# Cross-attention and a routed expert layer on one core: attention in steps of four heads, one norm pass, expert weight halves on VectorE

## The chip, the cores and the metric

The kernel runs on one core of a Trainium2 chip. The metric is the device time of one execution in microseconds (us); lower is better. Engines are named as in the profile: PE is TensorE (matmuls), PEld its weight loads, DVE is VectorE, ACT is ScalarE, POOL is GpSimd, SP issues DMA transfers.

## The reference

Eight batches of 256 rows of 256 numbers each, with a context of the same shape. First a gated cross-attention with 16 heads of 64 on a twice normalised input, then an expert layer in which each row goes to the one expert of four with the largest router value.

```python
xn = layernorm(layernorm_plain(x), gamma, beta)
q = (xn @ w_q).reshape(B, 256, 16, 64)
k, v = split(ctx @ w_kv)                      # each (B, 256, 16, 64)
attn = softmax(einsum('bqhd,bkhd->bhqk', q * 64 ** -0.5, k))
x = x + tanh(gate) * (einsum('bhqk,bkhd->bqhd', attn, v).reshape(B, 256, 1024) @ w_out + b_out)

n = layernorm_plain(x)
top = argmax(n @ Wr + br)                     # one expert of four for each row
x = x + (relu(n @ We1[top] + be1[top]) @ We2[top] + be2[top])
```

Both plain layernorms have no scale and no shift and an epsilon of 1e-5.

## The kernel before

Every large product is made in three products of rounded operands: a number is split into a high half (ScalarE's copy) and a low half (the difference, made by VectorE or POOL), and TensorE computes high x high, low x high and high x low. The helper `three` (L1148 to L1150) issues them, so its lines stand for Q/K, V, output and expert products alike; the operands' names tell them apart (`xt` is the normalised input, `ct` the context, `wo` the output weights, `h1t` the hidden layer).

The attention goes batch by batch and, in a batch, through eight pairs of heads. In a pair's step TensorE transposes the softmaxed scores of one pair (`transpose_p`, L1198), computes the scores of the next pair (L1186), does one of the batch's small jobs, multiplies the transposed scores with V (`attend`, L1210) and projects Q and K of the pair three steps on (`project_qk`). The jobs are the transposes of the next batch's context and input (`pc`, `px`, L1174), four quarter projections of V (`v1a` to `v0b`), two output projections (`out0`, `out1`) of the batch before, and the transposes, router and rank (`tf`, `lg`, `rk`) of the batch before for the expert layer. All jobs share one PSUM bank, and each waits until the job before it is evacuated (`m_done`, `m_free`); Q/K have two banks of their own, the scores two, the transposed scores two, the attend one.

Between scores and transposes stands the softmax of a head: VectorE's maximum (L846), ScalarE's exponential with its sum (L635), VectorE's reciprocal (L853), POOL's normalisation (L494). ScalarE also evacuates the transposes (L643) and makes the high halves of Q/K and of the attend's output (L628, L649), VectorE their low halves (L840, L859) and most job evacuations. Batches 1 to 6 run in a loop of two per turn; batches 0 and 7 are written out.

The input's two norms are two passes on VectorE (`norm_a`, `norm_b`, `norm_c`), each with moments, a reciprocal root from POOL and a scaling.

After the last batch comes a tail that is one chain: residual (L835), norm, transposes, router (L1232), choice of the expert (L886 to L898), rank of each row among its expert's rows (L1240), its place, the rows sent to memory by POOL's indirect DMA (`send`, L464), and a plan on VectorE (L1035 to L1059) that says for 19 tiles of 128 rows which expert and which rows they have. SP loads the rows of a tile (`load_rows`, L407), and the expert layer runs over the 19 tiles, in a loop of two tiles per turn with the ends written out. Its weights need halves too: 32 pieces of 512 columns (16 of w1, 16 of w2). Of these POOL makes 17 (`ffn_lo`, L550) and VectorE 15 (L1012). The first down product waits for all w2 halves.

Engines run their own instructions in the order written here and wait on semaphores; the order of the code is the order of the work.

Of the kernel before, what the change touches and what calls it, by code (L numbers as in the profile page):

```python
# [14 lines left out]
H, DH = 16, 64  # L15
# [13 lines left out]
AHEAD = 4  # L29
# [9 lines left out]
def attention_and_routed_ffn(nc, x, ctx, gamma, beta, w_q, w_kv, w_out, b_out, gate,  # L39
# [3 lines left out]
    with es:  # L43
# [42 lines left out]
        pt_sb = a_sb("pt_sb", [P, 2 * TB * S])  # L86
# [101 lines left out]
        qk_done, qk_hi, qk_lo = sem("qk_done"), sem("qk_hi"), sem("qk_lo")  # L188
# [5 lines left out]
        m_done, m_free = sem("m_done"), sem("m_free")  # L194

# [38 lines left out]
        BEFORE = ("px", "pc", "v0a", "v0b")  # L234
        FIRST = ("pc", "px", "v1a", "v1b", "v0a", "v0b")
        JOBS = ("pc", "out0", "out1", "px", "v1a", "v1b", "tf", "v0a", "lg", "v0b", "rk")
        LAST = ("out0", "out1", "v1a", "v1b", "tf", "lg", "rk")
        AFTER = ("out0", "out1", "tf", "lg", "rk")

        def job(b, name):  # L240

            if isinstance(b, int):
                lists = [BEFORE, FIRST] + [JOBS] * (B - 2) + [LAST, AFTER]
                return sum(len(l) for l in lists[:b + 1]) + lists[b + 1].index(name)
            return len(BEFORE) + len(FIRST) + len(JOBS) * (b - 1) + JOBS.index(name)

# [25 lines left out]
        FCH_DVE = 7  # L272
        FCH_POOL = 8
# [31 lines left out]
        def batches(eng_body, eng):  # L305


            eng_body(0, 0, 0)
            with eng.Fori(0, (B - 2) // 2) as i:
                eng_body(2 * i + 1, 1, i)  # L310
                eng_body(2 * i + 2, 0, i + 1)
            eng_body(B - 1, 1, (B - 1) // 2)

        def is_first(b):
            return isinstance(b, int) and b == 0

        def is_last(b):
            return isinstance(b, int) and b == B - 1

        def expert_tiles(step, eng):  # L320


            step(0, 0, 0, False)
            step(1, 1, 0, False)
            with eng.Fori(1, NG // 2 - 1) as i:
                step(2 * i, 0, i, False)
                step(2 * i + 1, 1, i, False)
            assert NG % 2
            for n in range(NG - 3, NG):
                step(n, n % 2, n // 2, n == NG - 1)  # L330
# [3 lines left out]
        def _(sp):  # L334
# [34 lines left out]
            def body(b, p, b_half):  # L369
                if not (isinstance(b, int) and b >= B - 2):  # L370

                    sp.wait_ge(m_done, job(b, "pc") + 1)
                    nb = b + 2
                    src = ctx[nb] if isinstance(b, int) else ctx[bass.ds(nb, 1)].rearrange("o r d -> (o r) d")
                    sp.dma_start(c_in[:, :].rearrange("p (t d) -> p t d", d=D),
                                 src.rearrange("(t p) d -> p t d", p=P)).then_inc(c_sem, 16)


            body(0, 0, 0)
            with sp.Fori(0, (B - 2) // 2 - 1) as i:  # L380
                body(2 * i + 1, 1, i)
                body(2 * i + 2, 0, i + 1)
            for b in range(B - 3, B):
                body(b, b % 2, b // 2)
# [19 lines left out]
            def load_rows(n, par):  # L404
                row = sp.value_load(g_r[0:1, n:n + 1] if isinstance(n, int) else g_r[0:1, bass.ds(n, 1)],
                                    min_val=0, max_val=ROWS - P)
                sp.dma_start(xg[:, par * RW:(par + 1) * RW], rows_dram[bass.ds(row, P), :]).then_inc(xg_in[par], 16)  # L407
# [6 lines left out]
            with sp.Fori(0, NG // 2 - 1) as i:  # L414
                for par in range(2):
                    n = 2 * i + par
                    sp.wait_ge(xfg_done, n + 1)
                    sp.wait_ge(idx_done, n + 1)
                    load_rows(n + 2, par)
            sp.wait_ge(xfg_done, NG - 2)  # L420
            sp.wait_ge(idx_done, NG - 2)
            load_rows(NG - 1, 0)
# [5 lines left out]
        def _(pool):  # L428
# [23 lines left out]
            def make_empty_row():  # L452

                pool.wait_ge(m_done, job(B - 2, "px") + 1)
                link2(g.memset(empty[:, :], 0.0))
# [3 lines left out]
            def send(b, p, b_half):  # L459

                wait(pool, pos_done, b + 1)
# [6 lines left out]

            def rstd_step(src, tmp, dst, ready, value, done):

                wait(pool, ready, value)
                link2(g.tensor_tensor(tmp[:, :], src[:, 1:2 * TB:2], eps_c[:, :], ALU.add))
                g.tensor_tensor(dst[:, :], tmp[:, :], mhalf_c[:, :], ALU.pow).then_inc(done, 1)

            def add_b_out(b):
# [3 lines left out]
                xb = x_all[:, b * n:b * n + n] if isinstance(b, int) else x_all[:, bass.ds(b * n, n)]  # L479
# [3 lines left out]
            def b_out_gated():  # L483
# [3 lines left out]
                link2(g.tensor_scalar(bo_b[:, :], bo_b[:, :], tanh_c[:, 0:1], None, ALU.mult))  # L487

            def normalise(u, par, j):
                pool.wait_ge(inv_done, 2 * u + j + 1)  # L490
                slot = 2 * par + j
                pv = p_sb[:, slot * TB * S:(slot + 1) * TB * S].rearrange("p (t k) -> p t k", t=TB)
                rs = inv_sum[:, slot * TB:(slot + 1) * TB].unsqueeze(2).broadcast_to((P, TB, S))
                g.tensor_tensor(pv, pv, rs, ALU.mult).then_inc(norm_done, 1)  # L494


            chain = {"base": count[0], "n": 0}
            PER_BATCH = 3

            def link2(ins):  # L500
                chain["n"] += 1
                ins.then_inc(pool_chain, 1)
                pool.wait_ge(pool_chain, chain["base"] + chain["n"])

            pool.wait_ge(consts_set, 1)
            rstd_step(mv, var_e, rstd, var_done, 1, rstd_done)
            rstd_step(mv, var_e, rstd, var_done, 2, rstd_done)
# [9 lines left out]
            base0 = chain["base"] + chain["n"]  # L517

            for j in range(2):
                normalise(0, 0, j)  # L520

            def body(b, p, b_half):
                first, last = is_first(b), is_last(b)
                chain["base"], chain["n"] = base0 if first else base0 + 2 + PER_BATCH * (b - 1), 0
                u0 = 8 * b
                for hp in range(HP):
                    if hp == 1 and not last:
                        rstd_step(mv, var_e, rstd, var_done, 2 * b + 3, rstd_done)
                    if not (last and hp == HP - 1):
                        for j in range(2):  # L530
                            normalise(u0 + hp + 1, (hp + 1) % 2, j)
                    if hp == 1 and not last:
                        rstd_step(mv, var_e, rstd, var_done, 2 * b + 4, rstd_done)
                    if hp == 2 and not first:
# [896 lines left out]
```

## Time and profile before

| | |
|---|---|
| median of three runs | 604.07 us (600.55 to 604.35) |
| profiled execution | 605.1 us |
| its span in the trace | 603.4 us |
| mean granted TensorE clock | 0.959 |
| busy share PE / PEld / DVE / ACT / POOL | 90 / 76 / 65 / 51 / 42% |

The span runs from the first to the last instruction of the execution; what lies around it is 1.7 us. All times inside the kernel are counted from the span's start.

### The profile page before, as it was taken

How to read it: one execution, taken by the hardware profiler on the slowest of the kernel's cores; microseconds unless marked ns; L12 is line 12 of the kernel's file. 1: busy time of each engine (PE TensorE's matmuls, PEld its weight loads, DVE VectorE, ACT ScalarE, POOL GpSimd, SP SyncE). 2: the span in 40 equal slices, each digit the busy share in tenths (PEclk: the TensorE clock that was granted, in tenths of full speed). 3: DMA queues.
4: the chain of work that ended last, by engine and by line, in shares of the span. 5: the costliest groups of instructions: out<-in, count | busy, mean ns of one | idle time of the engine just before them, and what ended most of it. 6: DMA issues, size and time to landing. Idle time of an engine off the chain costs nothing.

```text
span 603.4 us, 13331 instructions
## 1 busy us (share of the span) xinstructions
PE 546.0 (90%) x4202; PEld 456.8 (76%) x4203; DVE 389.9 (65%) x933; ACT 305.7 (51%) x891; POOL 250.4 (42%) x302
## 2 busy tenths in 40 slices
PE   1979999999999999999999999997721999999995
PEld 0867787888778778877877887885621898889995
DVE  5666577578577767856766776566388755555452
ACT  3756675575665666657566656657740111121111
POOL 2573444354345336344443633536465122232222
PEclk9979999999999999999999999999855899999999
DMA  8502510010010001001000000125621011111100
GB/s 288 182 11 71 168 62 1 1 38 2 1 37 2 1 0 37 1 1 38 1 1 1 19 1 1 46 106 196 228 68 27 18 37 44 35 37 35 44 18 16
DMA packets 19744, 28.95 MB, mean 48 GB/s; under 512 B 2287, under 2 KB 15984, under 8 KB 19568
## 3 DMA queue, kind: packets, MB, share of 16 engines
q1 hardware_dynamic: 12672, 14.09, 7.3%
q10 hardware_dynamic: 5344, 9.96, 4.7%
q0 software_dynamic: 1680, 4.22, 2.0%
q8 instruction: 35, 0.57, 0.4%
q14 instruction: 13, 0.11, 0.1%
HBM read 22.06 MB, written 6.60 MB: 47 GB/s over the span
## 4 chain that ended last, share of the span: by engine, by line
PE 86%; DVE 7%; ACT 2%; issue 2%; POOL 1%; DMA 1%; POOLq 0%; SPq 0%; DVEq 0%; ACTq 0%
PE bank L1148 19%; PE bank L1149 16%; PE bank L1150 16%; PE bank L1210 10%; PE bank L1186 9%; PE bank L1198 9%; PE bank L1365 3%; PE bank L1174 2%; DVE g_ex L1049 2%; PE bank L1232 1%; ACT p_sb L635 1%; DMA w_lo<-in_w_q 1%; POOL w_lo L511 1%; PE bank L1345 1%; DVE neg_max L846 1%
## 5 line engine op out<-in xcount | busy, mean ns | idle before, releaser
L494 POOL TENSOR_TENSOR p_sb<-p_sb,inv_sum 128x512 f32<-128x512 f32 x128 | 131.0, 1044 | 169.9 <-DVE inv_sum L853 169.6
L635 ACT ACTIVATE p_sb<-bank,neg_max 128x256 f32<-128x256 f32 x256 | 117.9, 473 | 30.4 <-DVE neg_max L846 30.2
L643 ACT ACTIVATE pt_sb<-bank 128x512 f32<-128x512 f32 x128 | 69.7, 597 | 105.0 <-PE bank L1198 104.3
L846 DVE TENSOR_REDUCE neg_max<-bank 128x2 f32<-128x512 f32 x128 | 82.4, 686 | 56.7 <-PE bank L1186 56.7
L1210 PE MATMUL bank<-pt_sb,v_sb 128*64 128x256 f32 x512 | 71.2, 400 | 4.3 <-DVE o_lo L859 3.6
L739 ACT ACTIVATE h1t_hi<-bank 128x512 fp32r<-128x512 f32 x38 | 20.7, 596 | 103.0 <-PE bank L1365 103.0
L1198 PE MATMUL bank<-ident,p_sb 128*128 128x128 f32 x512 | 67.7, 276 | 0.0
L1198 PEld LDWEIGHTS bank<-ident,p_sb 128*128 128x128 f32 x512 | 58.8, 143 | 1.1 <-issue 1.1
L598 POOL DMA_INDIRECT out_x<-y_sb,idx x19 | 19.1, 1004 | 85.9 <-DVE y_sb L1107 85.9
L1210 PEld LDWEIGHTS bank<-pt_sb,v_sb 128*64 128x64 f32 x512 | 31.9, 138 | 28.6 <-issue 15.0
L635 ACT ACTIVATION_READ_ACCUMULATOR p_sb<-bank,neg_max 128x1 f32 x256 | 51.9, 203 | 0.0
L840 DVE TENSOR_TENSOR qk_lo_sb<-bank,qk_hi_sb 128x512 fp32r<-128x512 f32 x64 | 43.5, 679 | 2.1 <-ACT qk_hi_sb L628 2.1
L1148 PE MATMUL bank<-xt_hi,w_hi 128*128 128x256 f32 x128 | 42.5, 332 | 1.7 <-DVE ct_lo L821 1.5
L1148 PE MATMUL bank<-w_hi,h1t_hi 128*128 x152 | 42.2, 277 | 1.1 <-DVE h1t_lo L1091 1.1
L1186 PE MATMUL bank<-qk_hi_sb 64*128 64x256 f32 x256 | 42.6, 329 | 0.3 <-ACT p_sb L635 0.3
L1149 PE MATMUL bank<-w_lo,h1t_hi 128*128 x152 | 42.0, 276 | 0.0
L1150 PE MATMUL bank<-w_hi,h1t_lo 128*128 x152 | 42.0, 276 | 0.0
L1148 PEld LDWEIGHTS bank<-xt_hi,w_hi 128*128 128x128 f32 x128 | 24.7, 193 | 22.6 <-issue 21.5
L628 ACT ACTIVATE qk_hi_sb<-bank 128x512 fp32r<-128x512 f32 x64 | 38.7, 605 | 1.9 <-PE bank L1150 1.9
L1148 PE MATMUL bank<-wo_hi,o_hi 128*128 128x256 f32 x128 | 38.5, 301 | 0.0
L1150 PE MATMUL bank<-ct_hi,w_lo 128*128 128x256 f32 x128 | 36.7, 287 | 0.0
L1149 PE MATMUL bank<-ct_lo,w_hi 128*128 128x256 f32 x128 | 36.7, 287 | 0.0
(148 smaller groups left out, 1443.6 us busy)
## 6 DMA issues: line engine op xcount, KB each, us to landing
w_lo<-in_we ACTq DMA_DIRECT2D x4, 1024.0 KB, 4.8
w_lo<-in_we ACTq DMA_DIRECT2D x1, 4096.0 KB, 13.5
xg<-expert_rows SPq DMA_DIRECT2D x19, 129.5 KB, 2.0
c_in<-in_ctx SPq DMA_DIRECT2D x8, 256.0 KB
expert_rows<-xn SPq DMA_DIRECT2D x5, 388.5 KB, 3.2
x_all<-in_x SPq DMA_DIRECT2D x1, 1792.0 KB, 10.7
x_all<-in_be ACTq DMA_DIRECT2D x1, 1536.0 KB, 6.2
w_lo<-in_w_q SPq DMA_DIRECT2D x2, 512.0 KB, 6.5
```

The costliest lines, as they stand in the source:

```text
L494: g.tensor_tensor(pv, pv, rs, ALU.mult).then_inc(norm_done, 1)
L628: a.activation(qk_pair(qk_hi_sb, slot), qk_ps[slot % 2][:, :], ACT.Copy).then_inc(qk_hi, 1)
L635: last = a.activation(p_sb[:, (slot * TB + t) * S:(slot * TB + t + 1) * S], s_ps[j][:, t * S:(t + 1) * S], ACT.Exp, bias=neg_max[:, slot * ...
L643: a.activation(pt_sb[:, j * TB * S:(j + 1) * TB * S], t_ps[j][:, :], ACT.Copy).then_inc(pt_done, 1)
L840: v.tensor_tensor(qk_pair(qk_lo_sb, slot), qk_ps[slot % 2][:, :], qk_pair(qk_hi_sb, slot).bitcast(F32), ALU.subtract).then_inc(qk_lo, 1)
L846: v.tensor_reduce(neg_max[:, slot * TB:(slot + 1) * TB], s_ps[j][:, :].rearrange("p (t k) -> p t k", t=TB), AX.X, ALU.max, negate=True).th ...
L1148: mm(outp, lh, rh, start=first and k == 0, stop=False)
L1149: mm(outp, lh, rl, start=False, stop=False)
L1150: last = mm(outp, ll, rh, start=False, stop=final and k == n - 1)
L1186: last = mm(s_ps[j][:, t * S:(t + 1) * S], q_of(qw, slot, j, t), k_of(kw, slot, j), start=(n == 0), stop=(n == 2))
L1198: last = nc.tensor.transpose(t_ps[j][:, kt * S + t * P:kt * S + (t + 1) * P], p_sb[:, c:c + P], ident[:, :])
L1210: last = mm(o_ps[half(j), 0:S], v_sb[:, c:c + DH], pt_sb[:, (j * TB + kt) * S:(j * TB + kt + 1) * S], start=(kt == 0), stop=(kt == TB - 1))
```

## The change

The attention runs in 32 steps of four heads, all written out. Scores take four PSUM banks, transposed scores two, and the attend shares a bank with the first of these. Two banks are left; Q/K projections and all other jobs take them in turn, and a job waits until the one two before it is evacuated (`bank_of`, `m_free, jb - 1`). In each step VectorE's maxima, reciprocals and evacuations stand ahead of its small jobs (norm, expert norm, places). POOL does the four normalisations of a step in a row. The rank and places of a batch come one batch later. The two plain norms become one pass with a factor from POOL (`twice_rstd`). All 32 low halves of the expert weights are made by VectorE. The expert tiles are written out.

```diff
-        s_ps = banks[0:2]
-        t_ps = banks[2:4]
+        s_ps = banks[0:4]
+        t_ps = banks[4:6]
         o_ps = banks[4]
-        qk_ps = banks[5:7]
-        m_ps = banks[7]
-        out_ps = (m_ps, qk_ps[0])
+        m_ps = banks[6:8]
...
+        JOBS = ("qa0", "out0", "qb0", "pc", "rk0", "qa1", "out1", "qb1", "px", "qa2", "v1a", "qb2", "v1b", "tf",
+                "qa3", "v0a", "qb3", "v0b", "lg")
...
+            def twice_rstd(value):
+
+                pool.wait_ge(var_done, value)
+                link(g.tensor_scalar(var_e[:, :], mv[:, 1:2 * TB:2], 1.0 + EPS, EPS * EPS, ALU.mult, ALU.add))
+                g.tensor_tensor(rstd[:, :], var_e[:, :], mhalf_c[:, :], ALU.pow).then_inc(rstd_done, 1)
...
+            def body(b, gq, p, n, first, last):
+                exponentials(n, 0)
+                exponentials(n, 1)
+                if n > 0:
+                    out_high(n - 1)
+                exponentials(n, 2)
+                exponentials(n, 3)
...
+                    qk_high(n + 1, 0)
+                evacuate_pt(n, 0)
+                evacuate_pt(n, 1)
...
+                    qk_high(n + 1, 1)
...
+                evacuate_pt(n, 2)
+                evacuate_pt(n, 3)
...
-            rest = FCH - FCH_DVE
+            w1_low(0, 2)
+            dve.wait_ge(rk6_done, 1)
+            link(v.tensor_copy(rkc[:, :], s_ps[0][:, 0:2 * TB * E]))
+            places(B - 2)
...
+            w1_low(11, FCH)
...
+            w2_low(0, 2)
             xg_low(0, 0)
             xg_low(1, 1)
             ex = expert_of(0)
-            for c in range(2, 4):
-                ffn_lo(w2_lo, w2_hi, c, f2_hi_done, f2_lo_done)
+            w2_low(2, 6)
             h_bias(0, 0, ex, 0)
-            for c in range(4, FCH - FCH_POOL):
-                ffn_lo(w2_lo, w2_hi, c, f2_hi_done, f2_lo_done)
+            w2_low(6, 9)
             h_bias(0, 0, ex, 1)
+            w2_low(9, FCH)
...
-                wait(pe, qk_lo, u - 1)
-                bank = qk_ps[hp % 2]
+                jb, hp, par = qk_job(n, k), 2 * (n % 4) + k, n // 4 % 2
+                wait(pe, m_free, jb - 1)
+                bank = bank_of(jb)
...
+                if gq == 0 and b >= 2:
+                    pe.wait_ge(m_free, job(b, "rk0") - 1)
+                    rank(b - 2, bank_of(job(b, "rk0"))).then_inc(m_done, 1)
```

On TensorE the end of a step looks like this. Before, in one pair's step of the last batch, a V projection stands between the scores (L1186) and the attend (L1210):

```order
L1186 MATMUL bank<-qk_hi_sb,qk_lo_sb 128x256 x2
L1186 MATMUL bank<-qk_hi_sb 128x256 x2
L1186 MATMUL bank<-qk_lo_sb,qk_hi_sb 128x256 x2
L1186 MATMUL bank<-qk_hi_sb,qk_lo_sb 128x256 x2
L1148 MATMUL bank<-w_hi,ct_hi 128x512
L1149 MATMUL bank<-w_lo,ct_hi 128x512
L1150 MATMUL bank<-w_hi,ct_lo 128x512
L1148 MATMUL bank<-w_hi,ct_hi 128x512
L1149 MATMUL bank<-w_lo,ct_hi 128x512
L1150 MATMUL bank<-w_hi,ct_lo 128x512
L1210 MATMUL bank<-pt_sb,v_sb 64x256 x4
```

After, the scores of four heads (L1125) run on, the attend of four heads (L1152) follows at once, and then the first Q/K projection of the next step (L1086):

```order
L1125 MATMUL bank<-qk_hi_sb,qk_lo_sb 128x256 x2
L1125 MATMUL bank<-qk_hi_sb 128x256 x2
L1125 MATMUL bank<-qk_lo_sb,qk_hi_sb 128x256 x2
L1125 MATMUL bank<-qk_hi_sb,qk_lo_sb 128x256 x2
L1152 MATMUL bank<-pt_sb,v_sb 64x256 x8
L1086 MATMUL bank<-xt_hi,w_hi 128x256
```

The kinds of work are the same; fewer changes from one kind to another are left.

On VectorE before, a pair's step in the last batch, with evacuations of V (L827) and of the expert layer's transposed input (L882):

```order
L859 TENSOR_TENSOR o_lo<-bank,o_hi 128x256
L846 TENSOR_REDUCE neg_max<-bank 128x2 x2
L840 TENSOR_TENSOR qk_lo_sb<-bank,qk_hi_sb 128x512
L853 RECIPROCAL inv_sum<-row_sum 128x2
L827 COPY v_sb<-bank 128x512
L853 RECIPROCAL inv_sum<-row_sum 128x2
L882 COPY xt_f<-bank 128x512
```

After, the third step of a batch, with the expert norm's scaling (L712) and the low half of the next batch's input (L744) in it:

```order
L775 TENSOR_REDUCE neg_max<-bank 128x2 x3
L781 RECIPROCAL inv_sum<-row_sum 128x2
L775 TENSOR_REDUCE neg_max<-bank 128x2
L781 RECIPROCAL inv_sum<-row_sum 128x2
L788 TENSOR_TENSOR o_lo<-bank,o_hi 128x512
L781 RECIPROCAL inv_sum<-row_sum 128x2 x2
L770 TENSOR_TENSOR qk_lo_sb<-bank,qk_hi_sb 128x512
L755 COPY v_sb<-bank 128x512
L712 TENSOR_SCALAR xf<-stage,mv,rstd 128x256 x2
L770 TENSOR_TENSOR qk_lo_sb<-bank,qk_hi_sb 128x512
L744 TENSOR_TENSOR xt_lo<-xt_f,xt_hi 128x512
L755 COPY v_sb<-bank 128x512
```

The job's evacuation now comes before the norm's scaling, which stands between two low halves.

On POOL, the end of the attention before, where halves of the expert weights (L550) stand around the norm's root and the sends (L464):

```order
L494 TENSOR_TENSOR p_sb<-p_sb,inv_sum 128x512 x2
L550 TENSOR_TENSOR w_lo<-w_lo,w_hi 128x512 x7
L472 TENSOR_TENSOR var_e<-mv,eps_c 128x2
L473 TENSOR_TENSOR rstd<-var_e,mhalf_c 128x2
L561 MEMSET ones_e 128x4
L562 IOTA g_io 128x19
L563 IOTA reg 128x4
L550 TENSOR_TENSOR w_lo<-w_lo,w_hi 128x512 x2
L464 DMA expert_rows<-stage,pos_i 9088x259 x4
L550 TENSOR_TENSOR w_lo<-w_lo,w_hi 128x512 x8
```

After, none of these halves is left there:

```order
L474 TENSOR_TENSOR p_sb<-p_sb,inv_sum 128x512 x4
L439 DMA expert_rows<-stage,pos_i 9088x259 x2
L453 TENSOR_TENSOR var_e<-mv,eps_c 128x2
L454 TENSOR_TENSOR rstd<-var_e,mhalf_c 128x2
L511 MEMSET ones_e 128x4
L512 IOTA g_io 128x19
L513 IOTA reg 128x4
L439 DMA expert_rows<-stage,pos_i 9088x259 x4
```

They stand on VectorE (`w1_low`, `w2_low` in the diff): 11 of w1 around the tail's chain, 5 behind the plan, and 16 of w2 among the first tiles' work.

## Rows read from the trace of the kernel before

**Rows 1.** Page: busy us (share of the span) and instructions of each engine.

```profile
PE 546.0 (90%) x4202; PEld 456.8 (76%) x4203; DVE 389.9 (65%) x933; ACT 305.7 (51%) x891; POOL 250.4 (42%) x302
```

**Rows 2.** Table by stretch: A:B, length, busy PE, PEld, DVE, ACT, POOL, PEclk, DMA, GB/s.

```profile
227.00:275.00 48.00, 48.00 (x399) 39.33 (x399) 34.23 (x88) 29.80 (x91) 20.85 (x24) 1.00 0.03 12
419.00:434.00 15.00, 12.95 (x76) 10.75 (x76) 5.42 (x17) 8.60 (x18) 9.20 (x8) 0.77 0.78 275
```

**Rows 3.** Timeline of the tail: start, duration, engine, line, operation, [idle before, releaser].

```profile
433.56 0.88 DVE L835 SCALAR_TENSOR_TENSOR stage<-bank,tanh_c,x_all 128x256 f32<-128x256 f32 x2 [0.72 <-PE bank L1150]
...
448.75 0.96 POOL L464 DMA_INDIRECT expert_rows<-stage,pos_i  x1 [0.30 <-issue]
...
460.58 3.09 DVE L1012 TENSOR_TENSOR w_lo<-w_lo,w_hi 128x512 fp32r<-128x512 f32 x5
...
464.65 1.09 PE L1345 MATMUL bank<-ident,xfg 128*128 128x128 f32 x4 [19.32 <-DVE xfg L1100]
...
475.75 0.28 PE L1148 MATMUL bank<-w_hi,h1t_hi 128*128 x1
```

**Rows 4.** Timeline, TensorE: the first V matmul, then batch marks (context transposes, L1174).

```profile
22.40 0.50 PE L1148 MATMUL bank<-w_hi,ct_hi 128*128 128x512 f32 x1
...
73.74 0.49 PE L1174 MATMUL bank<-ident,c_in 128*128 128x128 f32 x3
...
176.09 0.66 PE L1174 MATMUL bank<-ident,c_in 128*128 128x128 f32 x4 [1.49 <-issue]
...
278.02 0.65 PE L1174 MATMUL bank<-ident,c_in 128*128 128x128 f32 x4 [1.00 <-issue]
```

**Rows 5.** Timeline, TensorE, 202 to 207 us: one pair's step.

```profile
202.23 1.03 PE L1198 MATMUL bank<-ident,p_sb 128*128 128x128 f32 x8
203.20 0.38 PE L1186 MATMUL bank<-qk_hi_sb 64*128 64x256 f32 x2
...
204.10 0.50 PE L1148 MATMUL bank<-w_hi,ct_hi 128*128 128x512 f32 x1
...
205.70 1.08 PE L1210 MATMUL bank<-pt_sb,v_sb 128*64 128x256 f32 x8
206.71 0.39 PE L1148 MATMUL bank<-xt_hi,w_hi 128*128 128x256 f32 x1
```

**Rows 6.** Timeline of the other engines in the same step: the softmax.

```profile
204.20 1.29 DVE L846 TENSOR_REDUCE neg_max<-bank 128x2 f32<-128x512 f32 x2 [0.58 <-PE bank L1186]
...
204.93 0.48 ACT L635 ACTIVATE p_sb<-bank,neg_max 128x256 f32<-128x256 f32 x1 [0.49 <-DVE neg_max L846]
...
205.84 0.47 ACT L635 ACTIVATE p_sb<-bank,neg_max 128x256 f32<-128x256 f32 x1
...
206.24 1.04 POOL L494 TENSOR_TENSOR p_sb<-p_sb,inv_sum 128x512 f32<-128x512 f32 x1 [3.92 <-DVE inv_sum L853]
```

**Rows 7.** Timeline, TensorE: two long waits in the attention.

```profile
39.60 1.98 PE L1210 MATMUL bank<-pt_sb,v_sb 128*64 128x256 f32 x8 [3.17 <-DVE o_lo L859]
...
420.90 0.56 PE L1240 MATMUL bank<-hot,upper 128*128 128x8 f32 x2 [2.70 <-DVE hot L898]
```

**Rows 8.** Timeline: VectorE's choice and plan, and POOL's weight halves.

```profile
220.66 0.95 DVE L896 TENSOR_TENSOR score<-eq,e_w 128x8 f32<-128x8 f32 x1
...
449.21 10.36 DVE L1049 TENSOR_TENSOR g_ex<-g_ge 128x19 f32<-128x19 f32 x1
459.49 0.17 DVE L1050 SCALAR_TENSOR_TENSOR g_row<-g_io,g_sk 128x19 f32<-128x19 f32 x1
...
449.74 9.79 POOL L550 TENSOR_TENSOR w_lo<-w_lo,w_hi 128x512 fp32r<-128x512 f32 x8
```

**Rows 9.** Timeline, TensorE: hidden-layer transposes (L1365) of three expert tiles.

```profile
560.96 1.04 PE L1365 MATMUL bank<-ident,h 128*128 128x128 f32 x8
...
567.82 1.04 PE L1365 MATMUL bank<-ident,h 128*128 128x128 f32 x8
...
574.44 1.04 PE L1365 MATMUL bank<-ident,h 128*128 128x128 f32 x8
```

More of the change, by code:

```diff
@@ L303, in half, with quads @@
             return slice(DH * j, DH * j + DH)
[L305 to L318, printed above, removed]
-        def expert_tiles(step, eng):
[L323 to L329, printed above, removed]
+        def quads(eng_body):
+            for b in range(B):
+                for g in range(4):
+                    eng_body(b, g, b % 2, 4 * b + g, b == 0, b == B - 1)
+        def expert_tiles(step, eng):
+            for n in range(NG):
                 step(n, n % 2, n // 2, n == NG - 1)
@@ L367, in _ @@
                          ctx[1].rearrange("(t p) d -> p t d", p=P)).then_inc(c_sem, 16)
[L369 to L384, printed above, removed]
+            for b in range(B - 2):
+                sp.wait_ge(m_done, job(b, "pc") + 1)
+                sp.dma_start(c_in[:, :].rearrange("p (t d) -> p t d", d=D),
+                             ctx[b + 2].rearrange("(t p) d -> p t d", p=P)).then_inc(c_sem, 16)
             def pad(first_row, rows):
@@ L413, in _ @@
             load_rows(1, 1)
[L414 to L422, printed above, removed]
+            for n in range(NG - 2):
+                sp.wait_ge(xfg_done, n + 1)
+                sp.wait_ge(idx_done, n + 1)
+                load_rows(n + 2, n % 2)
             for n in range(2):
@@ L721, in _ @@
+            for c in range(6, FCH):
                 ffn_hi(w1_hi, w1_raw, c, f1_hi_done)
@@ L740, in step @@
                                  ACT.Relu).then_inc(h1t_hi_done, 1)
[L741 removed]
+                if n + 2 < NG:
                     xg_evacuate(n + 2, par)
@@ new lines, in body @@
+                if gq == 3 and not last:
+                    project_v(job(b, "v0b"), 0, 1, 1 - p)
+                    if not first:
+                        router(b)
+                transpose_p(n, 2)
+                transpose_p(n, 3)
+                if more:
+                    scores(n + 1, 0)
+                    scores(n + 1, 1)
+                else:
+                    pe.wait_ge(m_free, job(B, "out0"))
+                    project_out_pairs(job(B, "out0"), 0, 1, 0, HP - 4)
+                    rank(B - 2, s_ps[0]).then_inc(rk6_done, 1)
@@ L1390, in step @@
             def step(n, par, n_half, last):
-                other_block = par == 0 and not isinstance(n, int) or isinstance(n, int) and n == NG - 3
-                this = None if other_block else expert["next"]
+                this = expert["next"]
                 if not last:
@@ L1397, in step @@
                 hidden_t(n, par)
-                if not (last or isinstance(n, int) and n + 2 >= NG):
+                if n + 2 < NG:
                     x_in_tile(n + 2, par)
```

714 lines of the change are left out of this document (323 added, 391 removed).

## The prediction

> **What bounds the kernel now.** The page's busy shares come first: TensorE works 90% of the span, the others 76% or less, VectorE 65% [rows 1]. The table by stretch then says that this share is an average over unlike stages. In 227 to 275 us, inside the attention, TensorE is busy 48.00 of 48 us at granted clock 1.00 [rows 2]; in 419 to 434 us it is busy 12.95 of 15 at 0.77. From the end of attention (VectorE's residual at 433.56) to the first expert transpose (464.65) it waits, the last 19.32 us in one piece [rows 3]. So there are three questions: how much TensorE work a batch holds, what the tail waits for, and what the experts gain. The marks of a batch (the transposes of its context) lie on average (278.02 − 73.74)/4 = 51.07 us apart; without the "issue" idle of 1.49 and 1.00 that stands ahead of two of them, where a loop goes back, it is 50.45 [rows 4].
>
> **Attention, TensorE's own work.** The timeline of one pair [rows 5] prices the pieces by distance from start to start: eight transposes 0.97 (202.23 to 203.20), a pair's scores 0.90, six V matmuls ahead of the attend 1.60 (204.10 to 205.70), eight attend matmuls 1.01. A 128 to 256 wide matmul in a run of its kind takes 0.97/8 = 0.12, a 512 wide one 0.24 (204.10, 204.44 and so on); what is over falls where the array's shape changes (128 rows, 64 rows, 64 columns): the six pairs of scores would take 0.71 in a run, six V matmuls 1.42, so each change costs 0.1 to 0.2. A pair is 0.97 + 0.90 + 0.18 + 1.01 = 3.06, two are 6.12. The new step does the four heads as transposes 2 x 0.97, scores 12 x 0.118 + 0.1 = 1.52, 0.09 to the attend, attend 16 x 0.118 + 0.07 = 1.96: 5.51. It saves 0.61 a step, 2.4 a batch; projections and jobs are the same matmuls. Own work of a batch: 50.45 − 2.45 = **48.0 us**.
>
> **Attention, the new waits.** The price list of the softmax is [rows 6]: a maximum 0.61 to 0.65, an exponential with its sum 0.91 a head (204.93 to 205.84), a normalisation 1.04 on POOL; a 512-wide low half 0.62 (3.09/5 [rows 3]). I put a step together from these, with 0 at its first score. TensorE: scores to 1.52, attend of the step before to 3.57, first Q/K to 5.1, job one, two transposes, second Q/K, job two, two transposes. VectorE takes the first maximum at 1.0; ScalarE the exponentials from 1.7 to 3.5 and, after the output half, from 4.3 to 6.1; POOL's four normalisations end at 4.1, 5.1, 6.6 and 7.6. With an output projection (24 x 0.118 = 2.84) the first transposes come at 7.9, with V (1.41) at 6.5, so the chain is early by 2.8 or 1.4 us; the third normalisation is early by over 3. What waits is the projection bank. There are two in turn for all jobs, and a job waits until the one two before it is evacuated. Low half 0 is out at 7.4, 1.5 ahead of the second Q/K behind an output job; behind V at about the same time. In the first step of a batch the rank follows four short transposes and waits for low half 1; its projection ends at 10.4, high and low half take 0.6 each, so it is ready at some 11.85, with TensorE there at 10.8: **1.05 us**. In the second step VectorE's norm, affine and moments end 1.0 us late, which the third step meets at its second Q/K: **0.7**. The last gives **0.25**. A batch is 48.0 + 2.0 = **50.0 us** against 51.07. These waits are not in any row of before: below, nothing (all hidden); above, 2.70, the longest wait of this kind that the trace has (the rank behind the choice [rows 7]), at each of the three. I take my construction, as it is made of rows for each piece.
>
> By place: the first batch gains 2.1. V starts at 22.4 as before [rows 4]; two V, two Q/K and the first step's four chains bring the second step's first score to about 36.1, and steps of 8.97, 11.35 and 11.35 (there is no output job yet) end at 67.8; before's mark at 73.74 has 3.9 us more of TensorE work done (two Q/K projections 3.0, a score pair 0.9, an attend 1.0, less one transpose set 1.0), so the comparison is 67.8 + 3.9 = 71.7. Batch 1, which has no rank, takes 48.4, against 51.0: 2.6. Batches 2 to 6: 5 x 1.1 = 5.5. The last batch gains 2.4 of shape changes, 0.6 of back edge and most of the slow piece of 419 to 434 us: there the rank waits 2.70 for the choice [rows 7] and the clock falls; the change takes this rank a batch later, behind the last transposes. I take 4.6 (bounds 2.4 and 6). Sum **14.8**.
>
> **Edits at no cost.** One norm pass in place of two takes two moments and two scalings off VectorE in a batch; TensorE is the busy one [rows 2], so nothing comes of it but a shorter job queue, already counted. SP's context load and POOL's send wait a job later or earlier, with a step of some 12 us in between; if the send's cover goes, the residual two batches on waits, for about two sends of 0.96 [rows 3]. ScalarE's four we1 loads now sit in one place of batch 1: issue only.
>
> **The tail.** VectorE's g_ex takes 10.36 us where its neighbour in the plan takes 0.17, and it starts as eight low halves run on POOL, 9.79 us, and ends with them [rows 8]. The change takes all 17 halves off POOL, so the stall goes, 10.2, and two halves that VectorE made inside the tail's norm move behind it, 2 x 0.62: the plan is 11.4 earlier. What is late next is the rows: POOL's last send (448.75, 0.96 long [rows 3]) must land before SP may load the first tile, and it moves by the 1.2 alone. From its end to the present end of the plan (460.58) lie 10.9; less the landing, plus the 1.2, the load moves by about 10.8. But VectorE now makes 16 w2 halves in place of 8 before the first down product: 0.62 each, with 7 of them after the second bias. Of 10.8 thus 8 x 0.62 = 5.0 is paid, less 1.1 that lies under the landing: the first down product (475.75 now [rows 3]) comes **6.9** earlier beside the 14.8. Bounds: 10.8 if the halves lie under waits, 0.9 if all 16 (9.9) stand on the path. After the 19 us of idling TensorE starts the experts at half clock (four transposes take 1.09 there [rows 3], eight 1.03 in the attention [rows 5]), and it will again; a second gap while the halves are made may add some: one attend of eight is 1.98 at the half and 1.08 at the full clock [rows 5, 7], so 0.9 lost for each us of work; I put 1.5 (0 to 2.5).
>
> The shared rows bear on a rule: two engines do not share the pair of ports here, one waits the whole run of the other out. The Trainium skill, SBUF — State Buffer, section on the two separate sides, calls the pair VectorE shares with GpSimd an exclusive lock, and lets a VectorE instruction with two SBUF inputs contend with a GpSimd operation that reads SBUF. It agrees with g_ex; by it the plan's stall goes as above, but it speaks against four normalisations in a row: by it alone the time is that of the third rival, by my timetable 583.
>
> **Experts.** An expert tile is 6.62 within an iteration and 6.86 across a back edge (560.96, 567.82, 574.44 [rows 9]). Seven edges x 0.25 and the uneven first turns: **2.1** (0 if straight code is fetched as slowly as a loop's).
>
> **Sum.** −14.8 − 6.9 + 1.5 − 2.1 = −22.3. The profiled execution took 605.1 (span 603.4), the median is 604.07 and I hold the sum against the first: 605.1 − 22.3 = **583 us**. Median to median it would be 582; the difference is below the 1% (6 us) that a measurement of this kernel can tell from no change.
>
> **Rivals.** (1) *The waits are all hidden.* VectorE's order, evictions ahead of small jobs, does what the names say; then 2.0 x 6 batches = 12 us more come: 571, with part of the expert costs 575. For: VectorE is busy 34 of 48 us [rows 2]. Against: two banks only. Chance 0.15.
> (2) *The halves eat the plan.* All 16 halves, meant for an engine with time, lie on the path to the first down product: the tail gives 0.9 and not 6.9 (6 us), and with the clock at its 2.5 and not 1.5: 583 + 6 + 1 = 590. For: 15 of them follow the plan's last half with nothing between but small work. Against: TensorE has two up products to do meanwhile. Chance 0.15.
> (3) *The port makes VectorE the bound.* A small VectorE operation with two SBUF operands waits for the end of POOL's run: the choice's score took 0.95 where the next operation of its kind in the plan takes 0.17 [rows 8]. With four in a row it can wait up to 4.1. Three places in a batch (norm, FFN norm, places) with most of a run: 0.6 a step x 28 = 17 us: 600. For: g_ex [rows 8]. Against: by my timetable POOL's run ends at 7.6, before these jobs, which stand behind job one's eviction at 8 or later. Chance 0.1. Beside: the Trainium skill's page SBUF — State Buffer, section Who interferes with whom, says that the issue order, not the shape, decides who blocks; if VectorE is first, POOL waits and its slack covers that.
> (4) *Slower: the rank's wait drops the clock.* The trace has a gap of 1.49 without a drop [rows 4] and gaps of 2.70 and 3.17 with one [rows 7]. If the wait at the rank (1.05) grows past about 2.7, by a low half that ScalarE or VectorE makes 1.7 later, each of batches 2 to 7 pays 1.65 and then about 2.5 of half clock: 6 x 4.15 = 25: 583 + 25 = 608; where the third step's wait grows as well (2.0 and 2.5 more) in one batch of three, 617. I give it 612. Chance 0.1. It decides from a wait between 1.5 and 2.7.
> (5) *Straight code fetches slowly.* Then TensorE shows "issue" gaps in every step and there is no gain from the edges: +3 to +8, 590. Chance 0.05; the back edge is the only place with such gaps now.
>
> My own case has 0.45 (577 to 589). Faster by over 1% (under 598): my case, 1, 2, 5 and a part of 3, 0.84; within 1% (598 to 610): the rest of 3 and over half of 4, 0.1; slower (over 610): 0.06, the upper side of 4. The range of 8 in 10 leaves out 4's upper half and the best case of 1 with a tail that is free: 569 to 605.
>
> **What would show it.** Right: 24 score and 16 attend matmuls back to back; context marks 50.0 apart from batch 2 on; a gap of about 1 us at the rank and 0.7 in the third step; g_ex at 0.2; the last residual at about 419; the first down product at 454; expert tiles at 6.62 throughout. Wrong: a granted clock below 1 in the attention, TensorE waits at the four transposes (chain) and not at the banks, or a down product later than 460.

## The result and the profile after

The changed kernel takes 586.12 us (median of four runs, 584.98 to 587.47), the kernel before 603.97 in the same comparison: a ratio of 0.971, with a 95% interval of 0.969 to 0.974. 583 was forecast, within 569 to 605. The profiled execution took 587.47 us with a span of 585.7, so 17.7 us of span are gone.

The page's busy line (busy us, share, instructions), which answers to [rows 1]:

```profile
PE 526.2 (90%) x4202; PEld 457.0 (78%) x4202; DVE 360.2 (61%) x869; ACT 302.0 (52%) x859; POOL 221.0 (38%) x268
```

TensorE does the same 4202 matmuls in 20 us less of busy time, at the same share. The table by stretch (busy by engine, then granted clock) for a stretch of the attention, its end and the start of the experts, which answers to [rows 2]:

```profile
182.00:230.00 48.00, 47.12 (x409) 40.53 (x410) 31.52 (x83) 30.11 (x92) 21.42 (x23) 1.00 0.04 12
404.00:422.00 18.00, 16.62 (x145) 13.85 (x144) 13.14 (x38) 14.83 (x38) 6.26 (x6) 1.00 0.84 295
...
458.00:585.00 127.00, 121.17 (x838) 110.52 (x836) 64.99 (x122) 23.97 (x52) 34.09 (x53) 1.00 0.11 33
```

There are 409 matmuls in 48 us where 399 were, with 0.9 us of waiting; and the end of attention is at full clock, where 0.77 was granted before. The marks of the batches and TensorE's waits between two of them, which answer to [rows 4, 7]:

```profile
81.64 0.60 PE L1113 MATMUL bank<-ident,c_in 128*128 128x128 f32 x4
...
130.12 0.60 PE L1113 MATMUL bank<-ident,c_in 128*128 128x128 f32 x4
...
180.25 0.60 PE L1113 MATMUL bank<-ident,c_in 128*128 128x128 f32 x4
...
181.83 0.39 PE L1182 MATMUL bank<-hot,upper 128*128 128x8 f32 x2 [0.98 <-DVE qk_lo_sb L770]
...
203.13 0.39 PE L1086 MATMUL bank<-xt_hi,w_hi 128*128 128x256 f32 x1 [0.73 <-DVE qk_lo_sb L770]
...
230.38 0.60 PE L1113 MATMUL bank<-ident,c_in 128*128 128x128 f32 x4
```

Batch 1 takes 48.48, the next five 50.13 each. The two waits stand where the forecast put them, at the rank (0.98, forecast 1.05) and at the third step's second Q/K (0.73, forecast 0.7). The forecast's 0.25 in the fourth step isn't there. The first batch, in TensorE's timeline at the first V matmul, then at the first scores of steps two to five with the waits between them, which answers to the first row of [rows 4]:

```profile
26.49 0.80 PE L1086 MATMUL bank<-w_hi,ct_hi 128*128 128x512 f32 x1 [5.01 <-POOL w_lo L482]
...
37.28 0.39 PE L1125 MATMUL bank<-qk_hi_sb 64*128 64x256 f32 x2
...
46.47 0.66 PE L1113 MATMUL bank<-ident,xn 128*128 128x128 f32 x4 [1.61 <-DVE xn L712]
...
47.93 0.38 PE L1125 MATMUL bank<-qk_hi_sb 64*128 64x256 f32 x2
...
55.75 0.38 PE L1086 MATMUL bank<-xt_hi,w_hi 128*128 128x256 f32 x1 [0.36 <-DVE qk_lo_sb L770]
...
59.64 0.39 PE L1125 MATMUL bank<-qk_hi_sb 64*128 64x256 f32 x2
...
67.47 0.38 PE L1086 MATMUL bank<-xt_hi,w_hi 128*128 128x256 f32 x1 [0.36 <-DVE qk_lo_sb L770]
...
71.36 0.39 PE L1125 MATMUL bank<-qk_hi_sb 64*128 64x256 f32 x2
```

and in POOL's timeline the low halves that V waits for:

```profile
21.35 5.09 POOL L482 TENSOR_TENSOR w_lo<-w_lo,w_hi 128x512 fp32r<-128x512 f32 x4 [15.31 <-ACT w_hi L559]
```

V starts 4.1 us later than before, behind POOL's low halves, and at half clock. The tail, which answers to [rows 3, 8], first VectorE's timeline:

```profile
435.68 0.18 DVE L990 TENSOR_TENSOR g_ex<-g_ge 128x19 f32<-128x19 f32 x1
...
450.65 4.29 DVE L938 TENSOR_TENSOR w_lo<-w_lo,w_hi 128x512 fp32r<-128x512 f32 x7
```

and then TensorE's, with two marks of expert tiles, which answer to [rows 9]:

```profile
441.97 1.22 PE L1284 MATMUL bank<-ident,xfg 128*128 128x128 f32 x4 [10.17 <-DVE xfg L1038]
...
455.32 0.69 PE L1284 MATMUL bank<-ident,xfg 128*128 128x128 f32 x2 [3.68 <-DVE xfg L1038]
...
458.37 0.41 PE L1086 MATMUL bank<-w_hi,h1t_hi 128*128 x1
...
489.45 1.03 PE L1304 MATMUL bank<-ident,h 128*128 128x128 f32 x8
...
496.17 1.03 PE L1304 MATMUL bank<-ident,h 128*128 128x128 f32 x8
```

g_ex takes 0.18 us. The first expert transpose is 22.7 earlier than before, but TensorE then waits 3.68 us for a norm that stands on VectorE behind seven w2 halves. Expert tiles (last two rows) are 6.72 apart, neither the 6.62 nor the 6.86 of before.

### The profile page after: what moved, and what is told of

It reads as the page before. It is cut to its first block, busy times and chain, and to the rows that moved or that the text cites. A ratio compares the mean times of both kernels' runs of the same rounds, so it can differ in the third digit from the quotient of the medians.

```text
span 585.7 us, 11678 instructions
## 1 busy us (share of the span) xinstructions
PE 526.2 (90%) x4202; PEld 457.0 (78%) x4202; DVE 360.2 (61%) x869; ACT 302.0 (52%) x859; POOL 221.0 (38%) x268
## 4 chain that ended last, share of the span: by engine, by line
PE 73%; ACT 11%; DVE 10%; DMA 2%; issue 2%; POOL 1%; SPq 0%; POOLq 0%; DVEq 0%; ACTq 0%
PE bank L1086 17%; PE bank L1088 15%; PE bank L1087 15%; PE bank L1139 7%; ACT p_sb L579 7%; PE bank L1152 7%; PE bank L1125 6%; DVE qk_lo_sb L770 3%; PE bank L1304 3%; ACT qk_hi_sb L574 2%; DVE w_lo L938 1%; PE bank L1175 1%; PE bank L1113 1%; DVE neg_max L775 1%; DMA w_lo<-in_w_q 1%
## 5 line engine op out<-in xcount | busy, mean ns | idle before, releaser
L1152 PE MATMUL bank<-pt_sb,v_sb 128*64 128x256 f32 x512 | 62.3, 385 | 0.0
L579 ACT ACTIVATION_READ_ACCUMULATOR p_sb<-bank,neg_max 128x1 f32 x256 | 54.0, 211 | 0.0
L1086 PE MATMUL bank<-xt_hi,w_hi 128*128 128x256 f32 x128 | 42.9, 335 | 10.6 <-DVE qk_lo_sb L770 5.4
L1152 PEld LDWEIGHTS bank<-pt_sb,v_sb 128*64 128x64 f32 x512 | 33.9, 136 | 18.0
L1086 PEld LDWEIGHTS bank<-xt_hi,w_hi 128*128 128x128 f32 x128 | 24.8, 194 | 25.2 <-issue 17.1
L1086 PE MATMUL bank<-w_hi,h1t_hi 128*128 x152 | 42.8, 281 | 1.1 <-DVE h1t_lo L1029 1.1
L1125 PE MATMUL bank<-qk_hi_sb 64*128 64x256 f32 x256 | 39.6, 305 | 0.5 <-DVE qk_lo_sb L770 0.5
L781 DVE RECIPROCAL inv_sum<-row_sum 128x2 f32<-128x2 f32 x128 | 20.6, 162 | 29.6 <-ACT p_sb L579 25.2
L1086 PE MATMUL bank<-wo_hi,o_hi 128*128 128x256 f32 x128 | 36.8, 288 | 0.0
L1087 PE MATMUL bank<-xt_lo,w_hi 128*128 128x256 f32 x128 | 36.7, 287 | 0.0
## 6 DMA issues: line engine op xcount, KB each, us to landing
x_all<-in_x SPq DMA_DIRECT2D x1, 1792.0 KB, 11.3
```

The lines of the kernel that those rows point to most:

```text
L579: last = a.activation(p_sb[:, (h * TB + t) * S:(h * TB + t + 1) * S], s_ps[h][:, t * S:(t + 1) * S], ACT.Exp, bias=neg_max[:, h * TB + t:h ...
L1086: mm(outp, lh, rh, start=first and k == 0, stop=False)
L1087: mm(outp, lh, rl, start=False, stop=False)
L1125: last = mm(s_ps[2 * k + j][:, t * S:(t + 1) * S], q_of(qw, slot, j, t), k_of(kw, slot, j), start=(i == 0), stop=(i == 2))
L1152: last = mm(o_ps[half(j), k * S:(k + 1) * S], v_sb[:, c:c + DH], pt_sb[:, ((2 * k + j) * TB + kt) * S:((2 * k + j) * TB + kt + 1) * S], st ...
```

## The experiments

Each time is of one execution, profiled, unless an interval is given; the kernel before took 602.9 to 604.6 beside them. Executions differ by up to 1.7 us in the experts alone, where the tiles come 6.62 or 6.72 apart, so places inside the kernel are compared by their marks.

**V's high halves first.**

```diff
-            for c in SPLIT_THEN[:2]:
+            for c in SPLIT_THEN:
                 split_hi(c, None)
+            for c in range(CV, CO):
+                split_hi(c, {CV: wv_in}.get(c))
             qk_high(0, 0)
             qk_high(0, 1)
-            for c in SPLIT_THEN[2:]:
-                split_hi(c, None)
-            for c in range(CV, CO):
-                split_hi(c, {CV: wv_in}.get(c))
```

> The changed kernel, with one order put back: ScalarE makes the four high halves of the V weights ahead of the high halves of the first two Q/K projections, as the kernel before did. Theory A (the first batch was mis-sized because POOL's four low halves, 5.09 us, now start at 21.35 and not at 17.01, and V waits for them): V starts at about 21.4 in place of 26.49, TensorE's 5.01 us gap ahead of it goes, and with it the half clock of the V matmuls (0.43 apart, 0.24 at the full clock); the first scores of step 1 come 5 to 7 us earlier than 37.28, and so does the end: 579 to 582. Rival B (the softmax chain of the first step bounds it, V is hidden): the same step 1, within 1 us.

It took 578.59 us. POOL's timeline has the halves 5.7 us earlier:

```profile
15.66 5.00 POOL L482 TENSOR_TENSOR w_lo<-w_lo,w_hi 128x512 fp32r<-128x512 f32 x4 [9.69 <-ACT w_hi L559]
```

and TensorE's timeline:

```profile
21.16 0.50 PE L1084 MATMUL bank<-w_hi,ct_hi 128*128 128x512 f32 x1
...
30.03 0.39 PE L1123 MATMUL bank<-qk_hi_sb 64*128 64x256 f32 x2
```

V starts with no wait and at full clock, and step two 7.25 us earlier (37.28 to 30.03). Theory A; the gain is a little over its range. The span is 8.8 shorter than that of the changed kernel's profile (576.9 and 585.7); the other 1.5 are tiles at 6.62 in place of 6.72.

**The rank later.**

```diff
-                if gq == 0 and b >= 2:
-                    pe.wait_ge(m_free, job(b, "rk0") - 1)
-                    rank(b - 2, bank_of(job(b, "rk0"))).then_inc(m_done, 1)
...
                 transpose_p(n, 2)
                 transpose_p(n, 3)
+                if gq == 0 and b >= 2:
+                    pe.wait_ge(m_free, job(b, "rk0") - 1)
+                    rank(b - 2, bank_of(job(b, "rk0"))).then_inc(m_done, 1)
```

> The changed kernel, with the rank of batch b-2 moved on TensorE from ahead of the step's last two sets of transposes to behind them. Theory A (the 0.98 us wait at the rank is a wait for the second low half of Q/K that nothing else needs so early): the gap goes in the six batches 2 to 7 where it stands, the batch period falls from 50.13 to 49.1 to 49.2, and 5 batches gain 4.9 us: about 581. Rival B (VectorE's chain is what is late, and the wait only moves to the scores): period 50.1, time within 1 us.

It took 580.24. The marks are 178.65 and 227.83, a period of 49.18, and the rank has no wait: theory A.

**The moments earlier.**

```diff
                     norm_b(b + 1)
+                if gq == 1 and not first:
+                    ffn_norm_a(b - 1, job(b, "out1"))
                 if gq == 2 and not first:
                     ffn_norm_b(b - 1)
...
                     x_affine(b + 1, job(b, "px"))
-                if gq == 1 and not first:
-                    ffn_norm_a(b - 1, job(b, "out1"))
```

> The changed kernel, with VectorE's moments of the expert norm (second step of a batch) moved from behind the evacuation of the input's transposes to ahead of the second low half of Q/K. Theory A (VectorE ends the second step about 1 us late, and the third step's second Q/K pays 0.74 for it): the gap of 0.74 goes in batches 1 to 7, the period falls to about 49.4: about 582. Rival B (the third step waits because V's job is 1.4 us shorter than an output job, whatever VectorE does before): gap 0.5 to 0.74, time within 1.5 us.

It took 579.93. The period is 49.22 (177.74 to 226.96), the third step's wait is gone, the rank's is still 0.97: theory A. The period falls by 0.91, a little more than the wait of 0.73.

**Small jobs ahead of evictions.** This undoes what the change says of VectorE's order.

```diff
                 inverse_sums(n, 2)
                 inverse_sums(n, 3)
+                if gq == 1 and not last:
+                    norm_b(b + 1)
+                if gq == 2 and not first:
+                    ffn_norm_b(b - 1)
+                if gq == (1 if last else 3) and b >= 2:
+                    dve.wait_ge(m_free, job(b, "rk0") + 1)
+                    places(b - 2)
                 if n + 1 < NQ:
                     qk_low(n + 1, 0)
...
-                if gq == 1 and not last:
-                    norm_b(b + 1)
-                if gq == 2 and not first:
-                    ffn_norm_b(b - 1)
-                if gq == (1 if last else 3) and b >= 2:
-                    dve.wait_ge(m_free, job(b, "rk0") + 1)
-                    places(b - 2)
```

> The changed kernel, with one part undone: VectorE does the step's small job (norm, expert norm, places) ahead of the first low half and of the first job's evacuation, where POOL's four normalisations still run. Theory A (the small operations have two SBUF operands or a scaling and wait out POOL's run, which ends 7.6 us into the step): first low half 0.3 to 2.3 us later in steps two, three and four, waits at the second Q/K of 0.2, 2.3 and 2.3, some 4 us a batch, 20 to 28 in all: 606 to 615. Rival B (they take their own time only, 0.75 to 1.5): about 1.3 us a batch, 8 in all: 592 to 596. Rival C (there is slack, the order is worth nothing): 586 to 588.

It took 601.41, between A and B, with a period of 52.59 (182.02 to 234.61): 2.46 a batch. In VectorE's timeline, the second of the expert norm's two scalings, and two operations of the places:

```profile
204.11 1.12 DVE L712 TENSOR_SCALAR xf<-stage,mv,rstd 128x256 f32<-128x256 f32 x1
...
216.67 0.31 DVE L841 TENSOR_TENSOR pos<-rkc,run 128x4 f32<-128x4 f32 x1
...
217.08 0.89 DVE L843 TENSOR_TENSOR pos<-rkc,off 128x4 f32<-128x4 f32 x1
```

POOL's last two normalisations in the same two steps:

```profile
203.00 2.08 POOL L474 TENSOR_TENSOR p_sb<-p_sb,inv_sum 128x512 f32<-128x512 f32 x2 [0.26 <-DVE inv_sum L781]
...
215.92 2.04 POOL L474 TENSOR_TENSOR p_sb<-p_sb,inv_sum 128x512 f32<-128x512 f32 x2 [0.31 <-DVE inv_sum L781]
```

and TensorE's waits behind them:

```profile
205.89 0.39 PE L1086 MATMUL bank<-xt_hi,w_hi 128*128 128x256 f32 x1 [1.72 <-DVE qk_lo_sb L770]
...
219.29 0.39 PE L1086 MATMUL bank<-xt_hi,w_hi 128*128 128x256 f32 x1 [1.31 <-DVE qk_lo_sb L770]
```

A 128x256 scaling and a 128x4 addition end with a normalisation of POOL (205.2 behind 205.08, 217.97 behind 217.96). So the operations do wait for POOL, but about 0.7 in each of these two steps, for one normalisation and not for four: the run is broken where it waits for a reciprocal (0.26 and 0.31 in the rows), and an operation came through at the border of two (216.67, 0.31). Of the 2.46 a batch about 1.4 is thus waiting for POOL; the rest is the jobs' own time, which now stands ahead of a low half that TensorE waits for. The order is worth 15 us to this kernel.

**Scores and attend by pairs.** The same matmuls, with two more changes of the array's shape in a step.

```diff
                     scores(n + 1, 0)
-                    scores(n + 1, 1)
...
-                attend(n)
+                attend(n, (0,))
+                if more:
+                    scores(n + 1, 1)
+                attend(n, (1,))
```

> The changed kernel, with TensorE's order at a step's end put from scores of pair one, scores of pair two, attend of both, to scores one, attend one, scores two, attend two: the same matmuls with two changes of the array's shape more in a step. Theory A (a change costs 0.1 to 0.2 us of TensorE's time, and their fewer number is the gain of the steps of four heads): the first score of a step and the first Q/K behind it stand 0.2 to 0.35 us further apart, 5 to 10 us in all: 591 to 597. Rival B (the gain came from the waits, back edges and clock alone): distance and time as they were, 586 to 588.

It took 594.82. The period is 51.11 (183.29 to 234.40) against 50.13, so 0.98 a batch; over eight batches 7.8 of the 8.7 us. In TensorE's timeline, the first score of a step, the first Q/K behind it and the third step's wait:

```profile
198.29 0.39 PE L1125 MATMUL bank<-qk_hi_sb 64*128 64x256 f32 x2
...
202.13 0.39 PE L1086 MATMUL bank<-xt_hi,w_hi 128*128 128x256 f32 x1
...
206.49 0.39 PE L1086 MATMUL bank<-xt_hi,w_hi 128*128 128x256 f32 x1 [0.40 <-DVE qk_lo_sb L770]
```

and the same step of the changed kernel:

```profile
194.93 0.39 PE L1125 MATMUL bank<-qk_hi_sb 64*128 64x256 f32 x2
...
198.43 0.39 PE L1086 MATMUL bank<-xt_hi,w_hi 128*128 128x256 f32 x1
```

The distance is 3.84 against 3.50, so 0.34 a step and 0.17 for each of the two changes. The period shows less than four times 0.34, as the third step's wait falls from 0.73 to 0.40. Theory A.

**Eight halves back to POOL.**

```diff
             send(B - 1)
+            for c in range(8, FCH):
+                pool.wait_ge(f2_hi_done, c + 1)
+                g.tensor_tensor(ffn_chunk(w2_lo, c), ffn_chunk(w2_lo, c).bitcast(F32),
+                                ffn_chunk(w2_hi, c).bitcast(F32), ALU.subtract).then_inc(f2_lo_done, 1)
...
-            w2_low(6, 9)
+            w2_low(6, 8)
             h_bias(0, 0, ex, 1)
-            w2_low(9, FCH)
```

> The changed kernel, with one part undone: the last eight w2 low halves go back to POOL, behind its last send. Theory A (POOL's run of eight, some 10 us from 436 on, locks VectorE's operations with two SBUF operands, the five w1 halves behind the plan first): these end at about 446 and not 440, the first tile's norm behind them as well, and the first down product comes 2 to 6 us later than 458.4: 588 to 594. Rival B (two engines share the halves, no lock): the first down product 3 to 4 us earlier: 583.

It took 594.05, at the upper end of theory A's range, but it was g_ex that waited, as before the change; VectorE's timeline:

```profile
436.38 10.36 DVE L994 TENSOR_TENSOR g_ex<-g_ge 128x19 f32<-128x19 f32 x1
```

and POOL's:

```profile
436.90 9.80 POOL L520 TENSOR_TENSOR w_lo<-w_lo,w_hi 128x512 fp32r<-128x512 f32 x8
```

The first down product is at 463.55, 5.2 later than with all halves on VectorE; 0.7 of it was there already at the end of attention (last output matmul at 422.44, 421.72 in the changed kernel). Here the whole run of eight is waited out.

**The halves alone, in the kernel before.**

```diff
-        FCH_POOL = 8
+        FCH_POOL = 0
```

> The kernel before, with one part of the change alone: POOL makes none of the w2 low halves, VectorE makes all 16 (12 of them between the first tile's two biases). Theory A: g_ex takes 0.2 and not 10.36 us, the first expert transpose comes 9 to 11 us earlier than 464.65, the first down product 4 to 7 earlier than 475.75: 598 to 600. Rival B (VectorE's halves replace the stall one for one): within 1.5 us of 604.

It took 599.72. The first expert transpose comes at 453.38, 11.3 earlier than in [rows 3], the first down product at 470.26, 5.5 earlier; of both, 2.0 were there already at the last norm's transposes (437.15 and 439.16), which the edit doesn't touch. So the stall gives 9.3, and 5.8 of it go to the 12 halves (7.30 us on VectorE) between the first tile's two biases. Theory A.

**Expert tiles written out, in the kernel before.**

```diff
-            step(0, 0, 0, False)
-            step(1, 1, 0, False)
-            with eng.Fori(1, NG // 2 - 1) as i:
-                step(2 * i, 0, i, False)
-                step(2 * i + 1, 1, i, False)
-            assert NG % 2
-            for n in range(NG - 3, NG):
+            for n in range(NG):
                 step(n, n % 2, n // 2, n == NG - 1)
```

> The kernel before, with one part of the change alone: the expert tiles written out and not looped (on TensorE, ScalarE, VectorE and POOL). Theory A, the prediction's (each back edge costs 0.25 us and straight code has none): tiles at 6.62 throughout, 2 us less: 602. Rival B (what the changed kernel shows: without loops the down products go 0.118 apart and not 0.114): tiles at 6.72, 0 to 0.5 us less: 603.5 to 604.5.

It took 604.47, which is rival B's time, but by another way: the first eight distances are 6.62 or 6.63, as theory A said; then one is 8.04, with a wait of 0.99 for a tile's norm, and of the others most are 6.72 or 6.76.

**Seven halves left out, and the changed kernel again.** The first leaves the last seven low halves of w2 out, so raw weights stand in their place.

```diff
-            w2_low(9, FCH)
...
-                    pe.wait_ge(f2_lo_done, FCH)
+                    pe.wait_ge(f2_lo_done, 9)
```

> The changed kernel, with the last seven low halves of w2 not made (the unrounded remainder is left out of seven sixteenths of w2, and the raw weights stand in its place). Theory A (these seven, 4.29 us, are the 3.68 us gap of TensorE ahead of the first down product, and the half clock behind it is theirs too): gap gone, first down product 4.5 to 6 us earlier than 458.37, 580 to 582. Rival B (the hidden layer's own chain of transposes, relu and low halves takes as long): gap of 2 or more stays, 584 to 587.

It took 579.37. The first down product is at 451.92, 6.45 earlier, of which 0.96 were there at the end of attention: 5.5, the gap and the half clock. Theory A. All distances of its tiles but the last, shorter one are 6.62.

> The changed kernel as it is, profiled a second time. Theory A (the down products' distance of 0.118 in tiles 3 to 17, against 0.114 in the first, belongs to the program): the same tiles at 6.72. Rival B (it is a state of the execution): tiles at 6.62 or a change at another tile. Time 585 to 588, rank gap 0.98, third step's gap 0.74 in either case.

It took 587.67, with the waits of 0.97 and 0.72. Its tiles are 6.62 apart but for one of 7.97, where the rows came late (VectorE's timeline)

```profile
470.34 1.18 DVE L1038 TENSOR_SCALAR xfg<-xg 128x256 f32<-128x256 f32 x1 [1.58 <-DMA xg<-expert_rows]
```

and VectorE's scaling ran beside POOL's addition and took 1.18, 0.41 elsewhere (POOL's timeline):

```profile
470.71 0.65 POOL L527 TENSOR_TENSOR xb<-xg,b_b 128x256 f32<-128x256 f32 x1
```

So rival B: which of the two distances stands belongs to the execution, not to the program.

**The three orders together.** The edits of the first three runs in one kernel.

> The changed kernel, with the three orders of the first runs together: V's high halves first, the rank behind the last transposes, the moments ahead of the second low half. Theory A (three separate waits of TensorE, each paid once): the savings add up, 7.5 + 6 x 0.98 + 7 x 0.74 = 18.6 from about 586: 566 to 569, batch period 48.4. Rival B (behind each wait stands the next, so the second and third bring less): 571 to 575, with a new gap of 0.5 or more at one of the two places.

569.39 us (median of six), a ratio to before of 0.944 (0.941 to 0.947), where the change alone has 0.971 (0.969 to 0.974). Two marks of it:

```profile
170.16 0.60 PE L1111 MATMUL bank<-ident,c_in 128*128 128x128 f32 x4
...
218.48 0.60 PE L1111 MATMUL bank<-ident,c_in 128*128 128x128 f32 x4
```

The period is 48.32 and TensorE has no wait in it. It is 16.7 faster than the change alone, 18.6 were expected as the sum; in the period (50.13 − 48.32 = 1.81) the waits of 0.98 and 0.73 are gone in full, so theory A. The sum counted too much: in the changed kernel's trace the rank waits in five batches and not six (4.9 us in all), and the third step's second Q/K in six and not seven, with 0.27 in the last (4.7). With 7.4 of the first batch that is 17.0. In the two executions profiled the end of attention comes 17.8 earlier (421.72 to 403.90).

## Why the prediction was right, and where not

**Own work of a batch.** Forecast 48.0 us, from the changes of shape that go away. The kernel without waits has 48.32, and the run with the changes put back prices one at 0.17, where 0.1 to 0.2 was read from one pair's timeline. Right, 0.3 short.

**The new waits.** Forecast 1.05, 0.7 and 0.25, measured 0.98, 0.73 and none, each at the place named and released by the low half named. Taking each away alone shortened the period by 0.95 and 0.91, so they are shown causes. The period was 50.13 for 50.0. Rival 1 (all hidden) gave them 2.0 in six batches, 12 us; with both taken away the period falls by 1.81, some 11 us in six. The kernel of 569 is not that rival's case, as 7.4 us of it are the first batch.

**The first batch** is the step that failed: "V starts at 22.4 as before". It started at 26.49. The prediction kept before's time for V and didn't follow ScalarE's order: it now makes V's high halves behind those of the first two Q/K projections, POOL's low halves wait for them, and V for these. The gap of 5.01 also brought the half clock, which the term did not hold: V's twelve matmuls ran 0.43 apart in place of 0.24. Even so step two's first score came at 37.28 for a forecast 36.1, and that is luck: the forecast allows 13.7 us from the first V matmul to this score, and the run with V's high halves first needs 8.9 (21.16 to 30.03). The first step was sized some 5 us too long, which hid most of the late V. The other 2.4 lie in the three steps behind it, 10.65, 11.71 and 11.72 for 8.97, 11.35 and 11.35: TensorE waits 1.61 for the input's norm (`xn`) and twice 0.36 for a low half of Q/K, waits that the term has not. So step five's first score came at 71.36, not 67.8; with the 3.9 of work between, the batch lost 1.5 in place of a gain of 2.1. One order of ScalarE's gave 7.25, twice what the term was off.

**The last batch** gained 6.2 (11.9 by the end of attention, from 433.60 to 421.72, plus 1.5, less 2.5 of batch 1 and 4.7 of batches 2 to 6) for 4.6, just over its bound of 6: the clock was 1.00 from 404 to 422 us. No run moves this batch's rank alone, so how the 6.2 divides between the changes of shape, the back edge and the slow piece is not shown.

**The tail** was right as a sum and in its parts. The first transpose came 10.8 earlier beside the attention's gain, as forecast; the first down product 5.5, for 6.9 − 1.5 = 5.4. Rival 2's cost is in this: the seven halves alone cost 5.5.

**The experts** were mis-sized: 2.1 forecast, 0.3 measured (first down product to end 127.33, before 127.65). The back edges did go: an execution in which all tiles are 6.62 (the one with seven halves left out) has 1.9 less than [rows 9]'s kernel (111.0 against 112.9 over the last 17 distances). But in eight of the eleven executions with tiles written out, tiles came 6.72 and not 6.62 apart (in the profiled one the down products' matmuls go 0.118 and not 0.114 apart), or one tile came 1.2 to 1.4 late. Which of them comes, and why, is open.

**Rival 3** did not come, and the run that puts the small jobs into POOL's run shows that its cover was the order: 15 us. The 2.46 a batch are by luck the 2.4 that the rival was given (0.6 a step), as only about 1.4 of them is waiting for POOL, 0.7 at two places. By the Trainium skill, SBUF — State Buffer, section Who interferes with whom, a VectorE operation with two SBUF inputs and a GpSimd one that reads SBUF exclude each other for a whole instruction; g_ex's 10.36 us behind eight of them is longer than that, the 0.89 behind one normalisation is not. **Rival 4** did not come: no wait in batches 1 to 7 passes 1 us, and the clock held. **Rival 5** is refuted: TensorE's timeline shows no "issue" idle ahead of a matmul in the straight code of batches 1 to 7.

The sum in the end: +1.5 − 2.5 − 4.7 − 6.2 − 5.5 − 0.3 = −17.7 of span, for a forecast of −22.3; 3.6 of the 4.6 are the first batch, 1.8 the experts, 0.8 batches 2 to 6, and the last batch gave 1.6 back, without which the time would have been that much further off.

## What to carry to other kernels

When steps are merged, follow every engine's order once through the first step as well as the steady one: a producer two engines away (high half, low half, matmul) moved by two instructions and cost 7 us that the steady state never showed. Where a matmul engine is full, count changes of shape, here 0.17 us each, and then ask at each wait for a bank whether a job that could stand later is what waits. Small jobs of VectorE belong outside POOL's runs; in them a 128x256 scaling and a 128x4 addition cost here about 0.7 us each, most of one POOL operation.

## What the runs showed that was not expected

The same down products, 24 to a tile, go 0.114 us apart in some tiles and 0.118 in others, at a granted clock of 1.00, so a tile is 6.62 or 6.72. The rate can change at a wait and then lasts for many tiles (the run with pairs has a tile of 6.72, one of 7.96 with a wait of 1.00, then 14 of 6.62); two executions of one program differed (from tile 3 on, 6.72 in one, 6.62 in the other). What sets it is open.

A VectorE operation waited out eight POOL operations in a row (10.36 us), but another came through at the border of two normalisations that also followed each other without a gap (0.31 us). In the code POOL waits on a semaphore ahead of each operation in both cases, so what decides it is open.
